# Attention with 16 heads of 64: the inverses of the row sums reach the output tile by two DMAs through DRAM instead of transposes, widening and a copy

## The chip, the cores and the metric

The kernel runs on one core of a Trainium2 chip. Its engines are named as the profile names them: PE is TensorE (matrix products), PEld its weight loads, DVE is VectorE, ACT ScalarE, POOL GpSimd and SP SyncE, which issues most DMAs. The metric is device time in microseconds (us), lower is better. Times of one kernel differ by some tenths of a per cent from run to run.

## The reference

The program is a stack of twelve layers on x of shape 8 x 256 x 128 (batch, tokens, width). The change touches the two layers that attend with 16 heads of width 64, `L2_attn` (causal) and `L3_attn` (all keys). Cut to what matters, each computes

```
s    = q @ k.T * 64**-0.5                      # per batch and head, 256 x 256; q, k, v from x
p    = exp(s - max(s)); causal layer: 0 above the diagonal
out  = (p @ v) / sum(p)                        # causal layer: / (sum(p) + 1e-8)
x    = x + concat_heads(out) @ Wo (+ bo)
```

`L3_attn` first makes latent rows of width 64 from the normalised x, makes q, k and v from them, and turns q and k by rotary tables. The change concerns the division by `sum(p)` alone.

## The kernel before

Both layers are one function, `layer_attention_heads64` (`causal` is true for `L2_attn`). It works on pairs of heads: 8 batches of 8 pairs, so 64 steps n per layer, and 128 in all. A pair fills the 128 partitions of a transposed output tile `aoT`: head r has partitions 64r to 64r+63, and the 256 queries lie along the free axis.

Every engine has its own written order: a loop over iterations n, in which it does its part of step n, then of n-1 or n-2. Engines meet by semaphores, and an instruction that waits holds up everything behind it on its engine. In iteration n:

- PE: `scores(n)` (8 matmuls, L648), `spread_inverse(n-2)` (L690), the early jobs (the q and k products of a pair two steps ahead, L614 or L622), `weigh(n-2)` (probabilities by values, L683), in the causal layer `block_later(n)` (the mask, added after the row maxima are taken, L658), the late jobs, and `turn_probs(n-1)` (transposes of the probabilities, L668). Late jobs are the V products (L631), the output products O (L634), the transposes T of the rows (L605) and the latent products C (L609). They fall on some of the eight steps of a batch, so steps differ in length.
- DVE: in the causal layer `copy_turned(n-2)` (L527); then `maxima(n)` (L521), in `L3_attn` the two rotary products of a pair (`rotc`, `rots`, L509), `invert(n-1)` (reciprocal of the row sums, L534), `combine(n-2)` (L541), and the reads of the late jobs (V copies L514, sums into x L503).
- ACT: the exponentials with their row sums (L747), `copy_spread(n-2)` (L760), in `L3_attn` the copies of the turned probabilities (L755).
- POOL: `widen(n-1)` (L450), the rotary sum (L445), normalising rows.

The row sums `ssum` and their inverses `inv` lie with queries on partitions. The output tile has queries along the free axis. Before the change the inverses get there in four operations: POOL's `widen` copies each inverse 64 times along the free axis into `rinv` (128 x 256); PE's `spread_inverse` turns the two halves of `rinv` by transposes into the second half of the PSUM bank `psOR`; ACT's `copy_spread` copies that half into `spread` in SBUF; DVE's `combine` multiplies the first half of `psOR` (the output of `weigh`) by `spread` into `aoT`. `spread_inverse` also waits for the `combine` of the step before, as both halves share the bank, and `weigh` waits for `spread_ready`.

The jobs share the two PSUM banks `psA` by turns (`bank_of`): a job waits until the engine that reads the earlier job in its bank has done so (`await_bank`). In `L3_attn` DVE's `rotc` and `rots` products free the banks of the q and k products.

SP issues the loads of the layer and those for the next layer (`fetch_next`, L101), and has nothing else to do in these layers.

Of the kernel before, what the change touches and what calls it, by code (L numbers as in the profile page):

```python
# [5 lines left out]
F32 = mybir.dt.float32  # L6
BF16 = mybir.dt.bfloat16
I32 = mybir.dt.int32
ALU = mybir.AluOpType
# [5 lines left out]
B, S, D = 8, 256, 128  # L15
# [29 lines left out]
class Model:  # L45
# [60 lines left out]
    def sb(self, name, shape, dt=F32):  # L106
        return self.ctx.enter_context(self.nc.sbuf_tensor(name, shape, dt))
# [181 lines left out]
def layer_attention_heads64(m, pre, causal):  # L289
# [35 lines left out]
    with ExitStack() as es:  # L325
# [8 lines left out]
        else:  # L334
# [11 lines left out]
        V = [sb(f"V{i}", [P, TB, H * DH]) for i in range(2)]  # L346
        negm, ssum, inv = (sb(v, [P, 4, TB, 2]) for v in ("negm", "ssum", "inv"))
        rinv = [sb(f"rinv{i}", [P, TB, 2, DH]) for i in range(3)]
# [3 lines left out]
        spread, aoT = [sb(f"spread{i}", [P, S]) for i in range(2)], [sb(f"aoT{i}", [P, NP, S]) for i in range(2)]  # L352
        psS = [ps(f"psS{i}", [P, TB, S]) for i in range(3)]
        psT = [ps(f"psT{i}", [P, 2 * S]) for i in range(2)]
        psOR = ps("psOR", [P, 2, S])
        psA = [ps(f"psA{i}", [P, 2, S]) for i in range(2)]
        names = ("v_loaded", "rope_loaded", "o_loaded", "mask_set", "pool_chain", "dve_chain", "moments", "rooted", "first_h", "h_ready", "hi_ready", "added",
                 "job_ready", "qk_ready", "s_ready", "negm_ready", "mask_done", "exp_ready", "p_turned", "prT_ready", "pv_done",
                 "inverted", "rinv_ready", "r_ready", "spread_ready", "ao_ready")
        (v_loaded, rope_loaded, o_loaded, mask_set, pool_chain, dve_chain, moments, rooted, first_h, h_ready, hi_ready, added,  # L360
         job_ready, qk_ready, s_ready, negm_ready, mask_done, exp_ready, p_turned, prT_ready, pv_done,
         inverted, rinv_ready, r_ready, spread_ready, ao_ready) = (sem(n) for n in names)
        bank_read = [sem(f"bank_read{i}") for i in range(2)]
# [15 lines left out]
        def await_bank(eng, job):  # L379
            wait(eng, read_sem(job), place[job] // 2)  # L380

        @block.sync
        def _(sp):
            if not causal:
                sp.dma_start(rope[:], d["rope"]).then_inc(rope_loaded, 16)
            sp.dma_start(wv[:], d[f"{pre}_v"]).then_inc(v_loaded, 16)
            sp.dma_start(wqk[1][:], d[f"{pre}_qk"][:, 1]).then_inc(half_loaded, 16)
            out = d[f"{pre}_Wo"] if causal else d[f"{pre}_w_out"]
            sp.dma_start(wo[:], out.rearrange("(n p) c -> p n c", p=P)).then_inc(o_loaded, 16)
            if causal:  # L390
                sp.dma_start(bo[:], rows(d[f"{pre}_bo"]).to_broadcast((P, D))).then_inc(o_loaded, 16)
            m.fetch_next(sp)

        def await_half(eng, i):
# [6 lines left out]
        def _(pool):  # L401
# [59 lines left out]
            for n in range(FIRST, LAST):  # L461
                for group in slots[n]:
                    kind, b, j = group[0]
                    if kind == "P" and not causal:
                        rotate(b, j // 2)
                if 0 <= n - 1 < NN:
                    widen(n - 1)
# [9 lines left out]
        def _(dve):  # L477
# [51 lines left out]
            def invert(n):  # L529
                dve.wait_ge(exp_ready, 2 * n + 2)  # L530
                wait(dve, rinv_ready, n - 3)
                if causal:
                    link(nc.vector.tensor_scalar(ssum[:, n % 4], ssum[:, n % 4], 1e-8, None, ALU.add))
                nc.vector.reciprocal(inv[:, n % 4], ssum[:, n % 4]).then_inc(inverted, 1)  # L534

            def combine(n):
                b, j = n // NP, n % NP
                dve.wait_ge(pv_done, n + 1)
                if j == 0 and b >= 2:
                    await_job(dve, ("O", b - 2, TB - 1))  # L540
                nc.vector.tensor_tensor(aoT[b % 2][:, j], psOR[:, 0], spread[n % 2][:], ALU.mult).then_inc(ao_ready, 1)  # L541

# [32 lines left out]
        def _(pe):  # L575
# [95 lines left out]
            def weigh(n):  # L671
                b, j = n // NP, n % NP
                if j % 4 == 0:
                    for i in range(2):
                        await_read(pe, ("V", b, 2 * (j // 4) + i))
                pe.wait_ge(spread_ready, n + 1)
                for k in range(2):
                    first = k * P if causal else 0
                    width = S - first
                    for r in range(2):  # L680
                        hd = 2 * j + r
                        pe.wait_ge(prT_ready, 2 * n + r + 1)
                        ins = nc.tensor.matmul(psOR[r * DH:(r + 1) * DH, 0, first:S], V[b % 2][:, k, hd * DH:(hd + 1) * DH], prT[n % 2][:, r, k * S:k * S + width], start=(k == 0), stop=(k == 1))  # L683
                ins.then_inc(pv_done, 1)

            def spread_inverse(n):
                pe.wait_ge(rinv_ready, n + 1)
                wait(pe, ao_ready, n)
                for t in range(TB):
                    ins = nc.tensor.transpose(psOR[:, 1, t * P:(t + 1) * P], rinv[n % 3][:, t].rearrange("p r e -> p (r e)"), m.ident[:])  # L690
                ins.then_inc(r_ready, 1)

            for n in range(FIRST, LAST):
                if 0 <= n < NN:
                    scores(n)
                if 0 <= n - 2 < NN:
                    spread_inverse(n - 2)
                for group in early[n]:
# [11 lines left out]
        def _(act):  # L710
# [45 lines left out]

            def copy_spread(n):
                act.wait_ge(r_ready, n + 1)
                wait(act, ao_ready, n - 1)
                nc.scalar.copy(spread[n % 2][:], psOR[:, 1]).then_inc(spread_ready, 1)  # L760

            for n in range(FIRST, LAST):
                if causal and n == 1:
                    scale_half(1)
                if not causal and 0 <= n - 2 < NN:
                    copy_turned(n - 2)
                if 0 <= n - 2 < NN:
                    copy_spread(n - 2)
                for group in early[n]:
# [2744 lines left out]
```

## Time and profile before

| | |
|---|---|
| times of the kernel, 3 runs | median 2207.51 us (2204.32 to 2214.64) |
| profiled execution | span 2205.0 us |
| PE busy | 1954.8 us (89%) |
| DVE busy | 1396.6 us (63%) |
| ACT busy | 1111.8 us (50%) |
| POOL busy | 672.8 us (31%) |
| DMA | 111.96 MB, mean 51 GB/s |

The span runs from the first to the last instruction of one execution, and it lies 2.5 us under the median of the three timed runs. Busy shares are averages over twelve layers with different limits. `L2_attn` runs from about 1040 to 1374 us of the span and `L3_attn` from about 1526 to 1884 us.

### The profile page before, as it was taken

What the parts mean: (1) busy time and instruction counts of PE and PEld (TensorE: products, weight loads), DVE (VectorE), ACT (ScalarE), POOL (GpSimd) and SP (SyncE); (2) the same over time, 40 slices, a digit from 0 to 9 for tenths busy, and PEclk for the clock granted to TensorE, in tenths of its full rate; (3) what the DMA queues carried; (4) which work ended last, traced back from release to release, by engine and by line L of the source; (5) the groups of instructions that cost most, each with busy time, mean ns of one, the idle gap of its engine ahead of it and who ended that gap; (6) DMA issues with size and microseconds to landing.
All of it is one profiled execution on the core that took longest, in us unless ns stands there. A gap on an engine that the chain in (4) does not pass through costs nothing. (4 is left out here: it accounts for less than half of the span.)

```text
span 2205.0 us, 37324 instructions
## 1 busy us (share of the span) xinstructions
PE 1954.8 (89%) x12447; PEld 1164.0 (53%) x12447; DVE 1396.6 (63%) x3189; ACT 1111.8 (50%) x2819; POOL 672.8 (31%) x965
## 2 busy tenths in 40 slices
PE   6779999989997788867999998887999999699996
PEld 3535455434443455645666666665666666344443
DVE  6468889745453665487666666675666665566673
ACT  4325555644431467333555554432666666266763
POOL 7453432111102441300111111734433332523312
PEclk9959999999998799888999999896999999699997
DMA  1044132088661331001000000101000000443421
GB/s 43 4 106 92 49 81 52 2 200 198 155 155 31 93 89 39 26 10 38 2 1 1 2 1 5 36 23 45 1 1 1 1 1 1 107 90 76 87 55 31
DMA packets 118059, 111.96 MB, mean 51 GB/s; under 512 B 56165, under 2 KB 93840, under 8 KB 115856
## 3 DMA queue, kind: packets, MB, share of 16 engines
q1 hardware_dynamic: 79984, 91.76, 17.4%
q0 software_dynamic: 4608, 16.78, 3.1%
q10 hardware_dynamic: 33280, 1.05, 0.7%
q8 instruction: 103, 1.69, 0.3%
q14 instruction: 84, 0.69, 0.1%
HBM read 93.36 MB, written 15.20 MB: 49 GB/s over the span
## 5 line engine op out<-in xcount | busy, mean ns | idle before, releaser
L1126 DVE TENSOR_REDUCE L_xattn_mx<-L_xattn_psS 128x1 f32<-128x512 f32 x512 | 326.3, 683 | 119.3 <-PE L_xattn_psS L1264 115.5
L1374 ACT ACTIVATE L_xattn_PT<-L_xattn_psT 128x512 f32<-128x512 f32 x512 | 283.2, 600 | 95.6 <-PE L_xattn_psT L1276 89.9
L747 ACT ACTIVATE L_attn_pr<-L_attn_psS,L_attn_negm 128x256 f32<-128x256 f32 (+1 forms) x512 | 221.9, 445 | 52.8 <-PE L_attn_psS L658 34.2
L1264 PE MATMUL L_xattn_psS<-L_xattn_KR,L_xattn_QR 72*128 72x512 bf16 x512 | 212.4, 420 | 33.2 <-DMA L_xattn_QR<-L_xattn_q_parts 16.7
L521 DVE TENSOR_REDUCE L_attn_negm<-L_attn_psS 128x2 f32<-128x512 f32 x256 | 165.0, 686 | 116.4 <-PE L_attn_psS L648 116.2
L1276 PE MATMUL L_xattn_psT<-L_xattn_QR,L_xattn_KR 75*128 75x256 bf16 x1024 | 197.8, 278 | 3.8 <-ACT L_xattn_PT L1374 1.6
L1290 PE MATMUL L_xattn_psO<-L_xattn_PT,L_xattn_V 128*32 128x256 f32 x2048 | 190.9, 394 | 3.1 <-ACT L_xattn_PT L1374 1.1
L648 PE MATMUL L_attn_psS<-L_attn_qk 64*128 64x256 f32 x1024 | 145.6, 402 | 9.3 <-ACT L_attn_pr L747 9.2
L2296 DVE TENSOR_TENSOR L_ffn_act<-L_ffn_act,L_ffn_cwb 128x512 f32<-128x512 f32 x128 | 85.1, 689 | 100.6 <-ACT L_ffn_act L2464 76.7
L445 POOL TENSOR_TENSOR L_attn_qk<-L_attn_rotc,L_attn_rots 128x512 f32<-128x512 f32 x64 | 81.1, 1267 | 209.9 <-DVE L_attn_rotc L509 160.8
L2464 ACT ACTIVATE L_ffn_act<-L_ffn_psU 128x512 f32<-128x512 f32 (+1 forms) x132 | 78.4, 597 | 131.8 <-PE L_ffn_psU L2395 127.9
L1276 PEld LDWEIGHTS L_xattn_psT<-L_xattn_QR,L_xattn_KR 75*128 75x128 bf16 x1024 | 100.4, 100 | 76.6 <-issue 11.8
L450 POOL COPY L_attn_rinv<-L_attn_inv 128x256 f32<-128x256 f32 x128 | 51.0, 398 | 283.9 <-DVE L_attn_inv L534 283.9
L2395 PE MATMUL L_ffn_psU<-L_ffn_hT,L_ffn_wup 128*128 128x512 f32 x256 | 131.6, 604 | 2.5 <-ACT L_ffn_act L2464 2.5
L1290 PEld LDWEIGHTS L_xattn_psO<-L_xattn_PT,L_xattn_V 128*32 128x32 f32 x2048 | 89.8, 112 | 80.8 <-issue 24.6
L683 PE MATMUL L_attn_psOR<-L_attn_prT,L_attn_V 128*64 128x256 f32 (+1 forms) x1024 | 125.3, 365 | 5.7 <-ACT L_attn_spread L760 5.7
L2408 PE MATMUL L_ffn_psY<-L_ffn_act,L_ffn_wdn 128*128 128x512 f32 x256 | 128.4, 594 | 0.0
L668 PE MATMUL L_attn_psT<-ident,L_attn_pr 128*128 128x128 f32 x896 | 121.3, 275 | 0.0
L668 PEld LDWEIGHTS L_attn_psT<-ident,L_attn_pr 128*128 128x128 f32 x896 | 100.1, 140 | 38.4 <-issue 31.9
L1264 PEld LDWEIGHTS L_xattn_psS<-L_xattn_KR,L_xattn_QR 72*128 72x128 bf16 x512 | 52.0, 102 | 127.3 <-DVE L_xattn_mx L1126 73.7
L760 ACT COPY L_attn_spread<-L_attn_psOR 128x256 f32<-128x256 f32 x128 | 47.7, 373 | 136.8 <-PE L_attn_psOR L690 136.8
L1128 DVE TENSOR_REDUCE L_attn_mx<-L_attn_psS 128x2 f32<-128x512 f32 x128 | 84.4, 687 | 44.1 <-PE L_attn_psS L1264 43.5
(625 smaller groups left out, 3889.2 us busy)
## 6 DMA issues: line engine op xcount, KB each, us to landing
L_ffn_cwb<-L_ffn_weights_by_expert SPq DMA_DIRECT2D x32, 512.0 KB
L_ffn_cwb<-L_ffn_weights_by_expert POOLq DMA_DIRECT2D x32, 512.0 KB, 10.0
L_xattn_KR<-L_xattn_k_parts SPq DMA_DIRECT2D x84, 192.0 KB
L_xattn_QR<-L_xattn_q_parts SPq DMA_DIRECT2D x28, 288.0 KB
L_xattn_k_parts<-L_xattn_ks SPq DMA_DIRECT2D x48, 128.0 KB, 2.4
L_attn_QR<-L_attn_q_parts SPq DMA_DIRECT2D x14, 288.0 KB
L_attn_KR<-L_attn_k_parts SPq DMA_DIRECT2D x42, 96.0 KB
L_xattn_q_parts<-L_xattn_qs SPq DMA_DIRECT2D x48, 64.0 KB, 2.1
```

Source lines behind the costliest of these rows:

```text
L521: nc.vector.tensor_reduce(negm[:, n % 4, :, r], psS[g % 3][:], AX.X, ALU.max, negate=True).then_inc(negm_ready, 1)
L648: ins = nc.tensor.matmul(psS[g % 3][:, t], qk[b % 2][at, j, 0, t * P:(t + 1) * P], qk[b % 2][at, j, 1], start=(t == 0 or not causal), stop ...
L668: ins = nc.tensor.transpose(psT[r][:, at:at + P], pr[n % 3][:, r, t, k * P:(k + 1) * P], m.ident[:])
L683: ins = nc.tensor.matmul(psOR[r * DH:(r + 1) * DH, 0, first:S], V[b % 2][:, k, hd * DH:(hd + 1) * DH], prT[n % 2][:, r, k * S:k * S + widt ...
L747: ins = nc.scalar.activation(pr[n % 3][:, r, t, 0:width], psS[(2 * n + r) % 3][:, t, 0:width], ACT.Exp, bias=negm[:, n % 4, t, r:r + 1], a ...
L1126: nc.vector.reduce_max(mx[:, b % 2, u, hd:hd + 1], psS[n % 2][:], AX.X).then_inc(s_used, 1)
L1264: ins = nc.tensor.matmul(psS[n % 2][:, i * keys:(i + 1) * keys], QR[b % NB][0:PAIR, hd, t * P:(t + 1) * P], KR[b % NB][0:PAIR, hd, :], sta ...
L1276: ins = nc.tensor.matmul(psT[n % NPS][:, k], KR[b % NB][0:ROWS, hd, kt * P:(kt + 1) * P], QR[b % NB][0:ROWS, hd, :], start=True, stop=True)
L1290: ins = nc.tensor.matmul(psO[r:r + HW, g % 2], V[b % NV][:, kt, n % H], PT[n % NPT][:, kt], start=(kt == 0), stop=(kt == NKT - 1))
L1374: nc.scalar.activation(PT[n % NPT][:, 2 * u:2 * u + 2], psT[i % NPS][:], ACT.Exp).then_inc(exp_ready, 1)
L2395: ins = nc.tensor.matmul(psU[n % 2][:], wup[:, 2 * pair:2 * pair + 2].rearrange("p e f -> p (e f)"), hT[g % 2][:], start=True, stop=True)
L2408: ins = nc.tensor.matmul(psY[g % 2][:], wdn[:, pair], act_s[n % NA][:], start=False, stop=(pair == NP - 1))
```

## The change

The inverses no longer pass POOL, PE and ACT. `widen`, `spread_inverse` and `copy_spread` are gone, with `rinv` and the second half of the PSUM bank (`psOR` becomes `psO`). SP gets a loop over the 128 steps. For each step it waits for `inverted`, sends the 128 x 4 inverses to a DRAM buffer with a first DMA, turned so that the 256 inverses of one head lie in a row; waits until that DMA has landed (`inv_staged`); and reads the two rows back with a second DMA, each row into 64 partitions of `spread` (there are now three such tiles). `invert` writes its result with the heads outermost. `combine` waits for the second DMA of its step, and it is done one iteration later and earlier within the iteration: `combine(n-3)` ahead of `maxima(n)` in place of `combine(n-2)` behind `invert(n-1)`. `weigh(n)` waits for `ao_ready` of the step before, since `combine` has to have read the bank.

```diff
-        psOR = ps("psOR", [P, 2, S])
+        psO = ps("psO", [P, S])
+        inv_dram = nc.dram_tensor(f"{pre}_inverses", (4, 2, TB, P), F32, kind="Internal").ap()
...
+        def await_spread(eng, n):
+            if n >= 0:
+                eng.wait_ge(inv_spread[n % 3], 16 * (n // 3 + 1))
...
             m.fetch_next(sp)
+            for n in range(NN):
+                sp.wait_ge(inverted, n + 1)
+                await_spread(sp, n - 3)
+                sp.dma_start(inv_dram[n % 4].rearrange("r t p -> p (r t)"), inv[:, n % 4].rearrange("p r t -> p (r t)"), allow_slow_non_contiguous=True).then_inc(inv_staged, 16)
+                sp.wait_ge(inv_staged, 16 * (n + 1))
+                wait(sp, ao_ready, n - 2)
+                src = inv_dram[n % 4].rearrange("r t p -> r (t p)")[:, None, :].to_broadcast((2, DH, S))
+                sp.dma_start(spread[n % 3][:], src).then_inc(inv_spread[n % 3], 16)
...
-            def widen(n):
-                pool.wait_ge(inverted, n + 1)
-                wait(pool, r_ready, n - 2)
-                nc.gpsimd.tensor_copy(rinv[n % 3][:], inv[:, n % 4, :, :, None].to_broadcast((P, TB, 2, DH))).then_inc(rinv_ready, 1)
...
-                nc.vector.reciprocal(inv[:, n % 4], ssum[:, n % 4]).then_inc(inverted, 1)
+                nc.vector.reciprocal(inv[:, n % 4].rearrange("p r t -> p t r"), ssum[:, n % 4]).then_inc(inverted, 1)
...
                 dve.wait_ge(pv_done, n + 1)
+                await_spread(dve, n)
...
+                if 0 <= n - 3 < NN:
+                    combine(n - 3)
                 if 0 <= n < NN:
                     maxima(n)
...
-                if 0 <= n - 2 < NN:
-                    combine(n - 2)
...
-                pe.wait_ge(spread_ready, n + 1)
+                wait(pe, ao_ready, n)
...
-            def spread_inverse(n):
-                pe.wait_ge(rinv_ready, n + 1)
-                wait(pe, ao_ready, n)
-                for t in range(TB):
-                    ins = nc.tensor.transpose(psOR[:, 1, t * P:(t + 1) * P], rinv[n % 3][:, t].rearrange("p r e -> p (r e)"), m.ident[:])
-                ins.then_inc(r_ready, 1)
...
-            def copy_spread(n):
-                act.wait_ge(r_ready, n + 1)
-                wait(act, ao_ready, n - 1)
-                nc.scalar.copy(spread[n % 2][:], psOR[:, 1]).then_inc(spread_ready, 1)
```

Two places of the order follow. On DVE in `L3_attn`, in the middle of the layer, this stood in the order before (L521 maxima, L509 rotary products, L534 reciprocal, L541 combine, L514 copies of V):

```order
L521 TENSOR_REDUCE L3_attn_negm<-L3_attn_psS0 128x2
L521 TENSOR_REDUCE L3_attn_negm<-L3_attn_psS1 128x2
L509 TENSOR_TENSOR L3_attn_rotc0<-L3_attn_psA0,L3_attn_rope 128x512
L509 TENSOR_TENSOR L3_attn_rots0<-L3_attn_psA1,L3_attn_rope 128x512
L534 RECIPROCAL L3_attn_inv<-L3_attn_ssum 128x4
L541 TENSOR_TENSOR L3_attn_aoT0<-L3_attn_psOR,L3_attn_spread0 128x256
L514 COPY L3_attn_V0<-L3_attn_psA0 128x512
L514 COPY L3_attn_V0<-L3_attn_psA1 128x512
```

At the same place of the changed kernel, where lines are some numbers higher (L548 is combine, L540 the reciprocal, L520 the copies of V):

```order
L527 TENSOR_REDUCE L3_attn_negm<-L3_attn_psS0 128x2
L527 TENSOR_REDUCE L3_attn_negm<-L3_attn_psS1 128x2
L515 TENSOR_TENSOR L3_attn_rotc0<-L3_attn_psA0,L3_attn_rope 128x512
L515 TENSOR_TENSOR L3_attn_rots0<-L3_attn_psA1,L3_attn_rope 128x512
L540 RECIPROCAL L3_attn_inv<-L3_attn_ssum 128x2x2
L520 COPY L3_attn_V0<-L3_attn_psA0 128x512
L520 COPY L3_attn_V0<-L3_attn_psA1 128x512
L548 TENSOR_TENSOR L3_attn_aoT0<-L3_attn_psO,L3_attn_spread1 128x256
L527 TENSOR_REDUCE L3_attn_negm<-L3_attn_psS2 128x2
```

The combine stood behind the reciprocal of the step after its own. It now stands at the head of the next iteration, ahead of the maxima, behind two reciprocals that are younger than its own.

On SP in `L2_attn` the loads of the layer (`wo`, `bo`) and of the next (`region1`) were the last before the branch out of the layer:

```order
L386 DMA L2_attn_wv<-in_L2_attn_v 128x1024
L387 DMA L2_attn_wqk<-in_L2_attn_qk 128x1024
L389 DMA L2_attn_wo<-in_L2_attn_Wo 128x8x128
L391 DMA L2_attn_bo<-in_L2_attn_bo 128x128
L101 DMA region1<-in_ctx_rows 128x4x96
L101 DMA region1<-in_L2_xattn_pack 128x453
L325 UNCONDITIONAL_BRANCH
```

In the changed kernel the 128 DMAs of the 64 steps follow there (the last number of a row is the length of one contiguous run of elements):

```order
L394 DMA L2_attn_wo<-in_L2_attn_Wo 128x8x128
L396 DMA L2_attn_bo<-in_L2_attn_bo 128x128
L101 DMA region1<-in_ctx_rows 128x4x96
L101 DMA region1<-in_L2_xattn_pack 128x453
L401 DMA L2_attn_inverses<-L2_attn_inv 128x4x1
L405 DMA L2_attn_spread0<-L2_attn_inverses 128x1x256
L401 DMA L2_attn_inverses<-L2_attn_inv 128x4x1
L405 DMA L2_attn_spread1<-L2_attn_inverses 128x1x256
```

The DMAs alternate: one of 512 single elements to DRAM, one of 128 rows of 256 elements back. As built, the destination of the second has 128 partitions outermost, and its source has the two heads outermost, then 64 repeats, then 256 elements.

## Rows read from the trace of the kernel before

**Rows 1.** Busy us by stretch: PE, PEld, DVE, ACT, POOL; PEclk, DMA

```profile
1050.00:1345.00 295.00, 287.59 (x2118) 200.95 (x2115) 195.33 (x467) 156.51 (x586) 43.88 (x90) 1.00 0.01 1
1560.00:1850.00 290.00, 282.90 (x2065) 184.75 (x2062) 179.17 (x373) 182.38 (x586) 112.39 (x148) 1.00 0.01 1
```

**Rows 2.** Page, costliest groups; busy us, mean ns, idle before and who ended it

```profile
L450 POOL COPY L_attn_rinv<-L_attn_inv 128x256 f32<-128x256 f32 x128 | 51.0, 398 | 283.9 <-DVE L_attn_inv L534 283.9
...
L760 ACT COPY L_attn_spread<-L_attn_psOR 128x256 f32<-128x256 f32 x128 | 47.7, 373 | 136.8 <-PE L_attn_psOR L690 136.8
```

**Rows 3.** Timeline of PE, causal layer; start, length, [idle before <- by]

```profile
1206.44 0.44 PE L690 MATMUL L_attn_psOR<-ident,L_attn_rinv 128*128 128x128 f32 x2
1206.71 1.03 PE L614 MATMUL L_attn_psA<-L_attn_hT,region 128*128 128x256 f32 x4
...
1247.83 0.44 PE L690 MATMUL L_attn_psOR<-ident,L_attn_rinv 128*128 128x128 f32 x2
```

**Rows 4.** Timeline of PE, `L3_attn`

```profile
1700.88 0.44 PE L690 MATMUL L_attn_psOR<-ident,L_attn_rinv 128*128 128x128 f32 x2
...
1705.49 0.44 PE L690 MATMUL L_attn_psOR<-ident,L_attn_rinv 128*128 128x128 f32 x2
1705.86 1.14 PE L622 MATMUL L_attn_psA<-L_attn_cT,region 64*128 64x256 f32 x8
...
1713.08 1.13 PE L631 MATMUL L_attn_psA<-L_attn_wv,L_attn_cT 64*128 64x512 f32 x4 [0.45 <-DVE L_attn_rots L509]
...
1745.31 0.44 PE L690 MATMUL L_attn_psOR<-ident,L_attn_rinv 128*128 128x128 f32 x2
```

**Rows 5.** Timeline of DVE, causal layer

```profile
1206.61 1.29 DVE L521 TENSOR_REDUCE L_attn_negm<-L_attn_psS 128x2 f32<-128x512 f32 x2 [0.16 <-PE L_attn_psS L648]
...
1208.01 0.18 DVE L534 RECIPROCAL L_attn_inv<-L_attn_ssum 128x4 f32<-128x4 f32 x1
...
1208.59 0.42 DVE L541 TENSOR_TENSOR L_attn_aoT<-L_attn_psOR,L_attn_spread 128x256 f32<-128x256 f32 x1 [0.41 <-PE L_attn_psOR L683]
```

**Rows 6.** Timeline of DVE, `L3_attn`

```profile
1708.23 0.17 DVE L534 RECIPROCAL L_attn_inv<-L_attn_ssum 128x4 f32<-128x4 f32 x1
1708.32 0.39 DVE L541 TENSOR_TENSOR L_attn_aoT<-L_attn_psOR,L_attn_spread 128x256 f32<-128x256 f32 x1
1710.20 1.29 DVE L521 TENSOR_REDUCE L_attn_negm<-L_attn_psS 128x2 f32<-128x512 f32 x2 [1.49 <-PE L_attn_psS L648]
```

**Rows 7.** Line L1361 of `L3_xattn`, and DMA queues of 1957.4:1960 (packets, MB, share)

```profile
DMA to landing us min/median/max: 2.2/2.6/4.6
...
q10 hardware_dynamic: 1040, 0.03, 18.3%
```

**Rows 8.** A 64 KB load: its issue; DMA of 1959:1961, GB/s in 40 slices

```profile
1958.72 0.35 SPq L996 DMA_DIRECT2D L_xattn_ao<-L_xattn_o_heads  x1
...
GB/s 0 0 0 0 0 0 0 0 0 0 0 0 0 0 82 61 133 205 205 144 154 174 134 21 0 0 0 0 0 0 0 0 0 0 0 0 0 0 0 0
DMA packets 144, 0.07 MB, mean 33 GB/s; under 512 B 16, under 2 KB 144, under 8 KB 144
...
q1 hardware_dynamic: 144, 0.07, 11.2%
...
L_xattn_ao<-L_xattn_o_heads SPq DMA_DIRECT2D x1, 64.0 KB, 1.8
```

**Rows 9.** DMA of 873.9:874.2 (8 rows); of 129.6:130.7 (3 rows), and its issue

```profile
DMA packets 16, 0.00 MB, mean 14 GB/s; under 512 B 8, under 2 KB 16, under 8 KB 16
...
q1 hardware_dynamic: 28, 0.03, 22.0%
...
L920 SPq DMA_DIRECT2D L_xattn_KR<-L_xattn_ones x6: 699/738/793, 123.7 to 1903.4; - x6
```

**Rows 10.** End of the causal layer: DVE's last reciprocal, PE's last output products

```profile
1365.94 0.18 DVE L534 RECIPROCAL L_attn_inv<-L_attn_ssum 128x4 f32<-128x4 f32 x1
...
1369.93 3.84 PE L634 MATMUL L_attn_psA<-L_attn_wo,L_attn_aoT 128*128 128x128 f32 x32 [0.52 <-DVE L_attn_aoT L541]
```

More of the change, by code:

```diff
@@ L346, in layer_attention_heads64 @@
         V = [sb(f"V{i}", [P, TB, H * DH]) for i in range(2)]
-        negm, ssum, inv = (sb(v, [P, 4, TB, 2]) for v in ("negm", "ssum", "inv"))
-        rinv = [sb(f"rinv{i}", [P, TB, 2, DH]) for i in range(3)]
+        negm, ssum, inv = (sb(v, [P, 4, *shape]) for v, shape in (("negm", (TB, 2)), ("ssum", (TB, 2)), ("inv", (2, TB))))
         pr = [sb(f"pr{i}", [P, 2, TB, S]) for i in range(3)]
@@ L351, in layer_attention_heads64 @@
         warm = sb("warm", [P, 1])
-        spread, aoT = [sb(f"spread{i}", [P, S]) for i in range(2)], [sb(f"aoT{i}", [P, NP, S]) for i in range(2)]
+        spread, aoT = [sb(f"spread{i}", [P, S]) for i in range(3)], [sb(f"aoT{i}", [P, NP, S]) for i in range(2)]
+        inv_dram = nc.dram_tensor(f"{pre}_inverses", (4, 2, TB, P), F32, kind="Internal").ap()
         psS = [ps(f"psS{i}", [P, TB, S]) for i in range(3)]
         psT = [ps(f"psT{i}", [P, 2 * S]) for i in range(2)]
-        psOR = ps("psOR", [P, 2, S])
+        psO = ps("psO", [P, S])
         psA = [ps(f"psA{i}", [P, 2, S]) for i in range(2)]
@@ L358, in layer_attention_heads64 @@
                  "job_ready", "qk_ready", "s_ready", "negm_ready", "mask_done", "exp_ready", "p_turned", "prT_ready", "pv_done",
-                 "inverted", "rinv_ready", "r_ready", "spread_ready", "ao_ready")
+                 "inverted", "inv_staged", "ao_ready")
         (v_loaded, rope_loaded, o_loaded, mask_set, pool_chain, dve_chain, moments, rooted, first_h, h_ready, hi_ready, added,
          job_ready, qk_ready, s_ready, negm_ready, mask_done, exp_ready, p_turned, prT_ready, pv_done,
-         inverted, rinv_ready, r_ready, spread_ready, ao_ready) = (sem(n) for n in names)
+         inverted, inv_staged, ao_ready) = (sem(n) for n in names)
+        inv_spread = [sem(f"inv_spread{i}") for i in range(3)]
         bank_read = [sem(f"bank_read{i}") for i in range(2)]
@@ L465, in _ @@
                         rotate(b, j // 2)
-                if 0 <= n - 1 < NN:
-                    widen(n - 1)
                 b, at = n // NP + 2, n % NP
@@ L530, in invert @@
                 dve.wait_ge(exp_ready, 2 * n + 2)
-                wait(dve, rinv_ready, n - 3)
+                wait(dve, inv_staged, 16 * (n - 3))
                 if causal:
                     link(nc.vector.tensor_scalar(ssum[:, n % 4], ssum[:, n % 4], 1e-8, None, ALU.add))
-                nc.vector.reciprocal(inv[:, n % 4], ssum[:, n % 4]).then_inc(inverted, 1)
+                nc.vector.reciprocal(inv[:, n % 4].rearrange("p r t -> p t r"), ssum[:, n % 4]).then_inc(inverted, 1)
             def combine(n):
@@ L538, in combine @@
                 dve.wait_ge(pv_done, n + 1)
+                await_spread(dve, n)
                 if j == 0 and b >= 2:
                     await_job(dve, ("O", b - 2, TB - 1))
-                nc.vector.tensor_tensor(aoT[b % 2][:, j], psOR[:, 0], spread[n % 2][:], ALU.mult).then_inc(ao_ready, 1)
+                nc.vector.tensor_tensor(aoT[b % 2][:, j], psO[:], spread[n % 3][:], ALU.mult).then_inc(ao_ready, 1)
             if not causal:
@@ L682, in weigh @@
                         pe.wait_ge(prT_ready, 2 * n + r + 1)
-                        ins = nc.tensor.matmul(psOR[r * DH:(r + 1) * DH, 0, first:S], V[b % 2][:, k, hd * DH:(hd + 1) * DH], prT[n % 2][:, r, k * S:k * S + width], start=(k == 0), stop=(k == 1))
+                        ins = nc.tensor.matmul(psO[r * DH:(r + 1) * DH, first:S], V[b % 2][:, k, hd * DH:(hd + 1) * DH], prT[n % 2][:, r, k * S:k * S + width], start=(k == 0), stop=(k == 1))
                 ins.then_inc(pv_done, 1)
-            def spread_inverse(n):
-                pe.wait_ge(rinv_ready, n + 1)
-                wait(pe, ao_ready, n)
-                for t in range(TB):
-                    ins = nc.tensor.transpose(psOR[:, 1, t * P:(t + 1) * P], rinv[n % 3][:, t].rearrange("p r e -> p (r e)"), m.ident[:])
-                ins.then_inc(r_ready, 1)
             for n in range(FIRST, LAST):
@@ L695, in _ @@
                     scores(n)
-                if 0 <= n - 2 < NN:
-                    spread_inverse(n - 2)
                 for group in early[n]:
@@ L766, in _ @@
                     copy_turned(n - 2)
-                if 0 <= n - 2 < NN:
-                    copy_spread(n - 2)
                 for group in early[n]:
```

## The prediction

> **What bounds the kernel now.** The busy time by stretch comes first. In the steady part of `L2_attn` (causal) PE is busy 287.6 of 295 us, in that of `L3_attn` 282.9 of 290, at a granted clock of 1.00, with the DMA engines at 1% [rows 1]. DVE has 195 and 179 us there, ACT 157 and 182, POOL 44 and 112. So PE's order sets the pace, and what other engines lose counts only when it reaches PE. Then the timelines of PE, for the length of a step. A cycle of eight steps (one batch) takes 1247.83 - 1206.44 = 41.39 us in the causal layer, 5.17 a step [rows 3], and 1745.31 - 1700.88 = 44.43 us in `L3_attn`, 5.55 a step; a step without late jobs takes 1705.49 - 1700.88 = 4.61 us [rows 4]. Last the DMA rows, for what a small transfer takes from issue to landing [rows 7 to 9].
>
> **What goes away.** POOL's widening (51.0 us) and ACT's copy (47.7 us), 128 times each, waited for others far longer than they worked [rows 2] on engines that have room [rows 1]; I count them at nothing. PE loses two transposes a step. The next job starts 0.27 us after the first of them in the causal layer (1206.71 - 1206.44) [rows 3] and 0.37 us in `L3_attn` [rows 4]: 17 us and 24 us over 64 steps. The 24 are not all to be had. The V products wait 0.45 us for DVE's rotary products to free the bank [rows 4]; that DVE work starts with the maxima of scores that come no earlier within the step, so the two V steps of eight gain nothing. The O, T and C jobs behind `weigh` (three steps) use the same banks. I take half, 12 us (ends: 9, the three plain steps, and 24). In the causal layer the combine (0.42 us) now stands ahead of the maxima, where the gap behind a V copy is 0.16 us [rows 5]: 0.26 us in four steps of eight at most, 8 us in all; since the mask job that waits for the maxima has a little room I take 4. PE alone would thus give 17 - 4 + 12 = 25 us.
>
> **What is added: one spread.** First DMA, 512 single elements to DRAM, not in the trace. The nearest is a scatter of 1024 pieces of 32 bytes; it lands in 2.2 us at best, 2.6 in the median. Its packets cost 18.3% x 16 engines x 2.6 us / 1040 = 7.3 ns each on an engine [rows 7]. Half the pieces save 32 x 7.3 ns = 0.23 us: 2.0 us (ends 1.8 and 2.6).
>
> Second DMA, 128 rows of 1 KB. A 64 KB load of 128 rows of 512 bytes shows its first bytes 0.98 us after its issue (slice 15, 1959.70), its last at about 1960.18, and is in after 1.8 us, 0.35 later. It uses 16 x 11.2% x 2 us = 3.58 us of engine time; less 16 end marks, 27 ns a row [rows 8]. Between 32 bytes at 7.3 and 512 at 27 ns a line gives 48 ns for 1 KB. What matters is how many engines share the 128 rows. The end marks tell the number: 16 for 128 rows [rows 8], 8 for a transfer of 8 rows. A load whose destination has 3 rows outermost and whose source has 48 kept 22% of 16, some three engines, busy: the smaller count ruled [rows 9]. Our destination has 128 rows outermost, the source two heads. I take two engines: 64 x 48 ns = 3.1 us. The 3-row load also paid 0.73 us of issue against 0.35 [rows 8, 9], so the first bytes come 0.98 + 0.38 = 1.36 us after the issue. The DMA takes 1.36 + 3.1 + 0.35 = 4.8 us. Its upper end is the piece price of the 3-row load, 22% x 16 x 1.1 us / 28 = 138 ns [rows 9], 8.8 us for 64; its lower end is sixteen engines, 0.4 us.
>
> Whether source or destination decides, rows 9 leave partly open, for there the small side was the destination. The Trainium skill (DMA: Bandwidth & Descriptors, on why a DMA increments its semaphore by 16) says that the engines are the largest number up to 16 that divides the outermost counts of both sides, and warns of a leading broadcast; by that rule it is two and the time forecast below, and without it sixteen and the first rival's.
>
> With 0.1 us for SP to wake twice and 0.05 us for DVE, from inverse to usable spread: 0.1 + 2.0 + 0.1 + 4.8 + 0.05 = 7.05 us.
>
> **Who waits for it.** The combine blocks DVE; behind it are the maxima, hence the exponentials, PE's mask job, and in `L3_attn` the rotary products whose banks the V job awaits. In `L3_attn` the inverse is done at 1708.40, and a combine of 0.39 us must start by 1709.76 so as not to push the maxima of 1710.20: 1.36 us [rows 6]. Its combine comes one step later still, so in the shortest place there are 1.36 + 4.61 - 2 x 0.37 = 5.2 us. The V step behind two short steps is then 1.85 us late, and PE already waits there: 8 batches, 15 us. Elsewhere steps are longer.
>
> **The queue's own cycle.** Both DMAs go through SP's queue. The scatter of the next step has pieces on the same two engines, and they stand behind the 64 rows of the spread ahead. From the first bytes of one spread to those of the next: 3.1 us of rows, 1.0 us for the scatter from its first piece to its landing (2.0 less about 1.0 ahead of the first piece, as in rows 8), 0.1 us for SP, 1.36 us to the first bytes: 5.56 us. No step can be shorter in the mean. The trace does not show a small DMA behind a long one in such a pair; the rival B is that it does not wait. The Trainium skill (same page, on queues and rings) has each engine consume one queue's descriptors in order, which would hold the scatter; no row here shows it.
>
> **Sum.** Causal layer: the cycle rules, (5.56 - 5.17) x 64 = +25 us; PE's gain is swallowed. `L3_attn`: the cycle equals the old mean step, so the end is 0 from below; from above the late V steps cost 15 and PE gives 12, and two short steps in a row fall behind the cycle by up to 1.3 us more each; I take +6 (ends 0 and +15). At the end of each layer nothing hides the chain: the last inverse is out at 1366.12, the spread would be there at 1373.2, and the output products began at 1369.93 right behind the last combine [rows 10]: 3 us, twice, +6. In all 25 + 6 + 6 = +37 us on a span of 2205.0 us, 2242. The median of the runs lies 2.5 us above the span, so 2244 us, 1.7% slower. With 2.9 to 3.6 us for the rows, the cycle is 5.36 to 6.06 us and the case's own range 2225 to 2305.
>
> **Rivals.**
> A, sixteen engines share the rows. The spread takes 0.98 + 0.4 + 0.35 = 1.7 us, the chain 4.0 us, within the 5.2; nothing waits, and the tail (1366.12 + 4.0 against 1369.93) costs nothing. PE's 25 us remain: 2180 us of span, 2182. For it: 16 marks on every 128-row load [rows 8]; against it: the 3-row load [rows 9].
> B, two engines, but the scatter is not held behind the rows. The causal layer then has a loop of two steps: chain 7.05, combine 0.42, maxima to inverse 1208.19 - 1206.61 = 1.58 [rows 5], some gaps: 9.1 us, 4.56 a step, under PE's 4.9; it gains 13. `L3_attn` +3, the ends +6: -4 us, 2203. For it: SP, DMA engines and DVE are nearly idle here [rows 1]; against it: one queue.
> C, each row costs more on two engines that fetch one DRAM row again and again. At 70 ns the cycle is 6.9 us: (1.75 + 1.4) x 64 = +202 us, 2407; at 138 ns 11.3 us and some 760 us. For it: the 3-row load; against it: that load wrote into single partitions.
>
> **Chances.** Forecast 0.55, A 0.20, B 0.18, C 0.07. About 0.5%, 11 us, is what a measurement of this kernel can tell from no change. A is faster; B is within it; forecast and C are slower, with a hundredth from the forecast's low edge given to faster for PE gains larger than half: faster 0.21, same 0.18, slower 0.61. The range from 2178 to 2305 takes in A, B and the forecast's own.
>
> **What would show it.** Right: rows of the second DMA with 4.5 to 5.5 us to landing and two end marks; DVE idle ahead of the combine, ended by that DMA, in most causal steps; causal steps near 5.5 us on average with PE waiting at the mask job; V steps of `L3_attn` longer. A shows 16 marks, some 2 us to landing, and steps shorter by 0.27 to 0.37 us. B shows 5 us to landing, yet causal steps under 5 us. C shows landings beyond 6 us. I am wrong in the base if the first DMA takes over 3 us, or if the granted clock in these layers leaves 1.00 as PE idles.

## The result, and the profile after

The changed kernel takes 2816.5 us (median of 4 runs, 2812.64 to 2818.26) against 2208.57 us before: a ratio of 1.2743, 95% interval 1.2712 to 1.2775. It is slower by 608 us. The forecast was 2244 us with a range up to 2305: the side was right, the size was not. Its profiled execution has a span of 2814.0 us.

The combines count the steps. The view by stretch for line L548 (us, DVE busy and count, PEclk, DMA share, GB/s):

```profile
1100.00:1600.00 500.00, 21.63 (x51) 0.81 0.08 14
1900.00:2400.00 500.00, 20.81 (x49) 0.79 0.08 14
```

A causal step now takes 500 / 51 = 9.8 us and one of `L3_attn` 500 / 49 = 10.2 us, in place of 5.17 and 5.55 [rows 3, 4]. The granted clock, 1.00 before [rows 1], is 0.8 in the mean, between its two levels of 1.2 and 2.4 GHz, while PE is busy 355 and 352 us of 550 in the two layers and waits for the rest. The page's groups name the waits (busy, mean ns, idle before and who ended it):

```profile
L690 PE MATMUL L_attn_psO<-L_attn_prT,L_attn_V 128*64 128x256 f32 (+1 forms) x1024 | 179.8, 489 | 446.8 <-DVE L_attn_aoT L548 446.8
...
L548 DVE TENSOR_TENSOR L_attn_aoT<-L_attn_psO,L_attn_spread 128x256 f32<-128x256 f32 x128 | 54.3, 424 | 654.7 <-DMA L_attn_spread<-L_attn_inverses 612.6
```

PE's weigh waits for the combine, and the combine for the spread, 612.6 us in all (before, DVE idled 32.9 us ahead of it): of the size of the loss. The timelines of SP and of DVE show one such step in the causal layer:

```profile
1300.50 0.51 SPq L405 DMA_DIRECT2D L_attn_spread<-L_attn_inverses  x1
1301.11 0.42 SPq L401 DMA_DIRECT2D L_attn_inverses<-L_attn_inv  x1
1309.30 0.51 SPq L405 DMA_DIRECT2D L_attn_spread<-L_attn_inverses  x1
1311.14 0.35 SPq L401 DMA_DIRECT2D L_attn_inverses<-L_attn_inv  x1
```

```profile
1309.20 0.42 DVE L548 TENSOR_TENSOR L_attn_aoT<-L_attn_psO,L_attn_spread 128x256 f32<-128x256 f32 x1 [8.79 <-DMA L_attn_spread<-L_attn_inverses]
1309.54 1.28 DVE L527 TENSOR_REDUCE L_attn_negm<-L_attn_psS 128x2 f32<-128x512 f32 x2
1310.74 0.16 DVE L539 TENSOR_SCALAR L_attn_ssum<-L_attn_ssum 128x4 f32<-128x4 f32 x1
1310.93 0.18 DVE L540 RECIPROCAL L_attn_inv<-L_attn_ssum 128x4 f32<-128x4 f32 x1
```

SP issues the first DMA (L401) at 1301.11 and can issue its spread (L405) only at 1309.30. That is the price that I had put at 2.0 us: line L401 has from issue to landing

```profile
DMA to landing us min/median/max: 7.6/8.3/9.8
```

The combine at 1309.20 waited for a spread issued at 1300.50; in [rows 5] it waited 0.41 us, for PE. Behind it stand the maxima and the reciprocal (1310.93), which SP needs for the next first DMA (1311.14).

The very first DMA of the layer has the queue to itself. The DMA view of 1041:1051 (GB/s in 40 slices of 0.25 us):

```profile
GB/s 0 0 0 0 0 0 0 6 2 0 0 0 0 0 0 0 0 0 0 0 0 0 0 0 0 0 0 0 0 66 0 0 0 0 0 0 0 0 0 0
DMA packets 529, 0.02 MB, mean 2 GB/s; under 512 B 528, under 2 KB 528, under 8 KB 528
...
L_attn_inverses<-L_attn_inv SPq DMA_DIRECT2D x1, 2.0 KB, 8.9
```

Its 512 pieces and 16 end marks (the last packet of each engine, which counts up the semaphore) are sent between 1042.75 and 1043.25 (the 66 is a load of code). It was issued at 1041.85, so it landed at 1050.75: for 7.5 us no byte of it moves, and it has not landed. The pieces are sent as fast as I had counted; what is late is their landing. I read this as late receipts of the writes; the trace has no event for a receipt. The Trainium skill (DMA: Bandwidth & Descriptors, Anatomy of one DMA, told there for DMAs that GpSimd issues) puts most of a DMA's fixed cost of about 2 us into the receipt of the write, heaviest for HBM. This row, of a DMA that SP issued, has more than three times as much between its last byte and its landing.

### The profile page after: what moved, and what is told of

It is laid out like the page before. It is cut to its first block and busy times, and to the rows that moved or that the text cites. A ratio compares the mean times of both kernels' runs of the same rounds, so it can differ in the third digit from the quotient of the medians.

```text
span 2814.0 us, 36798 instructions
## 1 busy us (share of the span) xinstructions
PE 2116.9 (75%) x12191; PEld 1275.1 (45%) x12191; DVE 1390.9 (49%) x3189; ACT 1068.0 (38%) x2691; POOL 626.6 (22%) x837
## 5 line engine op out<-in xcount | busy, mean ns | idle before, releaser
L690 PE MATMUL L_attn_psO<-L_attn_prT,L_attn_V 128*64 128x256 f32 (+1 forms) x1024 | 179.8, 489 | 446.8 <-DVE L_attn_aoT L548 446.8
L548 DVE TENSOR_TENSOR L_attn_aoT<-L_attn_psO,L_attn_spread 128x256 f32<-128x256 f32 x128 | 54.3, 424 | 654.7 <-DMA L_attn_spread<-L_attn_inverses 612.6
L690 PEld LDWEIGHTS L_attn_psO<-L_attn_prT,L_attn_V 128*64 128x64 f32 x1024 | 83.3, 177 | 529.1 <-DVE L_attn_aoT L548 365.2
L675 PEld LDWEIGHTS L_attn_psT<-ident,L_attn_pr 128*128 128x128 f32 x896 | 142.8, 184 | 63.2 <-issue 51.0
L655 PE MATMUL L_attn_psS<-L_attn_qk 64*128 64x256 f32 x1024 | 168.8, 454 | 2.6 <-ACT L_attn_pr L745 2.0
L675 PE MATMUL L_attn_psT<-ident,L_attn_pr 128*128 128x128 f32 x896 | 168.6, 347 | 0.0
L655 PEld LDWEIGHTS L_attn_psS<-L_attn_qk 64*128 64x128 f32 x1024 | 104.8, 220 | 42.9 <-issue 29.8
```

The lines of the kernel that those rows point to most:

```text
L655: ins = nc.tensor.matmul(psS[g % 3][:, t], qk[b % 2][at, j, 0, t * P:(t + 1) * P], qk[b % 2][at, j, 1], start=(t == 0 or not causal), stop ...
L675: ins = nc.tensor.transpose(psT[r][:, at:at + P], pr[n % 3][:, r, t, k * P:(k + 1) * P], m.ident[:])
L690: ins = nc.tensor.matmul(psO[r * DH:(r + 1) * DH, first:S], V[b % 2][:, k, hd * DH:(hd + 1) * DH], prT[n % 2][:, r, k * S:k * S + width], ...
```

## The experiments

Each run changes the changed kernel. The runs came in three sets; `before` measured 2201.69, 2209.61 and 2208.16 us beside them. The last two runs below were timed four times, the others once.

**How the pieces lie in DRAM.** Five runs change where the first DMA writes. All but the first of them read two rows of a weight in the second DMA, and so leave out the inverses; the line for it is

```diff
-                src = inv_dram[n % 4].rearrange("r t p -> r (t p)")[:, None, :].to_broadcast((2, DH, S))
+                src = d[f"{pre}_v"][0:2, None, 0:S].to_broadcast((2, DH, S))
```

Pieces of 16 bytes:

```diff
+                sp.dma_start(inv_dram[n % 4].rearrange("r t p -> (r t p)").rearrange("(p x) -> p x", x=2 * TB), inv[:, n % 4].rearrange("p r t -> p (r t)")).then_inc(inv_staged, 16)
```

> The first DMA writes the inverses in 128 pieces of 16 bytes in place of 512 of 4 bytes, in the order in which they lie, so the second DMA spreads wrong values; all else, the waits too, stays. Theory P (the price is in the receipts of small writes to DRAM: the trace of after has the pieces of the first scatter out within 0.4 us of their start, and the end marks 5.5 to 7.6 us later, some 14 ns for each of 512): a quarter of the pieces costs 1.8 us in place of 7.3, the DMA lands in about 3 us where it stands alone and 4 to 5 behind the rows of the spread ahead, a step falls from 9.5 to 9.9 us to about 6, the total to 2280 to 2400 us. Rival R (the two engines of the spread are what holds the scatter): the pieces on those two engines still stand behind 64 rows, landing stays at 8 us, the total at 2750 to 2820. Rival L (shared 64-byte lines are what is slow, not small pieces): a line is shared by 4 pieces in place of 16, a landing between 3 and 5 us, not told from P here.

Pieces of 4 bytes, 64 bytes apart:

```diff
+        apart = nc.dram_tensor(f"{pre}_apart", (4, 2, TB, P, 16), F32, kind="Internal").ap()
+                sp.dma_start(apart[n % 4].rearrange("r t p x -> p (r t) x")[:, :, 0], ...
```

> The first DMA writes its 512 pieces of 4 bytes 64 bytes apart, each in a line of its own, to a buffer that nobody reads; the second DMA spreads two rows of a weight in place of the inverses, so the values are wrong. Waits and counts stay. Theory P (each small write has its price): landing stays near 8 us, total 2750 to 2820 us. Rival L (writes that share a line are done one after another): landing falls to 2 to 3 us alone, 4 to 5 behind the rows, total 2250 to 2400 us. Rival R (two engines of the spread hold it): unchanged, as P; the lone first scatter tells P from R, 8.9 us by P, under 3 by R.

Pieces of 4 bytes, 16 bytes apart:

```diff
+        apart = nc.dram_tensor(f"{pre}_apart", (4, 2 * TB, P, 4), F32, kind="Internal").ap()
+                sp.dma_start(apart[n % 4, :, :, 0].rearrange("a p -> p a"), ...
```

> As the run with each piece in a line of its own, but the 512 pieces of 4 bytes lie 16 bytes apart, in the order of the changed kernel: 4 pieces a line, all from one engine, coming apart in time as an engine goes through its partitions. Values spread are a weight's. Theory L1 (0.45 us a piece of a line): a lone landing of 2.8 to 3.6 us, total 2220 to 2290 us. Two engines on one line being the cause: under 2 us alone, total 2205 to 2235 us. Pieces of one line coming apart in time being the cause: above 2.5 us alone.

Pieces of 4 bytes, 8 bytes apart:

```diff
+        apart = nc.dram_tensor(f"{pre}_apart", (4, P, 2 * TB, 2), F32, kind="Internal").ap()
+                sp.dma_start(apart[n % 4, :, :, 0], ...
```

> The first DMA writes its 512 pieces of 4 bytes 8 bytes apart, the four of a partition side by side, so that a 64-byte line gets 8 pieces, all from one DMA engine; nobody reads them, and the second DMA spreads two rows of a weight. So far a lone first scatter landed in 8.9 us with 16 pieces of 4 bytes a line from two engines, in 1.8 us with one a line, and in 1.5 us with 4 pieces of 16 bytes a line. Theory L1 (the receipts are late in proportion to the pieces of a line, some 0.45 us for each): a lone landing of 4 to 5.5 us, total 2300 to 2500 us. Theory L2 (they are late where two engines write one line, or where consecutive pieces of a line come apart in time): a lone landing under 2 us, total 2205 to 2235 us.

Dense, in the order of the partitions:

```diff
+        loose = sb("loose", [P, 4, 2, TB, 2])
+                sp.dma_start(inv_dram[n % 4].rearrange("r t p -> (r t p)").rearrange("(p x) -> p x", x=2 * TB), loose[:, n % 4, :, :, 0].rearrange("p r t -> p (r t)"), ...
```

> The 512 pieces of 4 bytes are dense again, 16 to a 64-byte line as in the changed kernel, but in the order of the partitions, so that the four pieces of a partition lie side by side and the 16 of a line come from one DMA engine, one after another (DVE writes the inverses with gaps, so that they leave as single elements). Nobody reads them; the spread takes two rows of a weight. Lone landings so far: 8.9 us with 16 a line from two engines, 3.7 and 4.8 with 8 from one, 2.4 with 4, 1.8 with 1. If the number of small pieces on a line decides: 7 us or more alone, total 2650 to 2850 us. If two engines on one line, or pieces of a line coming far apart in time, make the price: under 4 us alone, total 2210 to 2420 us.

Measured, with the landing of the first DMA of each layer (causal, then `L3_attn`), which no spread precedes, from its issue to the last of its end marks:

| pieces | pieces in 64 bytes | lone landings us | all landings, min / median / max | total us |
|---|---|---|---|---|
| 4 bytes, dense, in the order of the heads (changed kernel) | 16 | 8.9, 9.1 | 7.6/8.3/9.8 | 2816.5 |
| 4 bytes, dense, in the order of the partitions | 16 | 7.3, 7.3 | 7.3/8.5/10.6 | 2763.15 |
| 4 bytes, 8 apart | 8 | 3.7, 4.8 | 3.4/5.1/6.8 | 2402.11 |
| 4 bytes, 16 apart | 4 | 2.4, 2.4 | 2.0/3.1/4.3 | 2224.75 |
| 4 bytes, 64 apart | 1 | 1.8, 1.8 | 1.7/2.8/4.3 | 2210.91 |
| 16 bytes side by side | 4 | 1.5, 1.6 | 1.4/2.7/4.4 | 2224.54 |

The two ends of the table in SP's timeline, dense in the order of the partitions and then 64 bytes apart:

```profile
1049.27 0.61 SPq L402 DMA_DIRECT2D L_attn_inverses<-L_attn_loose  x1
1056.60 0.61 SPq L406 DMA_DIRECT2D L_attn_spread<-in_L_attn_v  x1
```

```profile
1046.62 0.38 SPq L402 DMA_DIRECT2D L_attn_apart<-L_attn_inv  x1
1048.44 0.60 SPq L406 DMA_DIRECT2D L_attn_spread<-in_L_attn_v  x1
```

The same 512 pieces of 4 bytes land in 1.8 us when each has 64 bytes to itself, and the total falls by 606 us. The sending makes no difference: in every layout of 4-byte pieces the lone DMA's are out within 0.4 us. So theory P (each small write has its price: 2750 to 2820 us expected with 64 bytes apart) and rival R (the rows on two engines) both fall. Neither the number of pieces nor their size alone decides either: the run dense in the order of the partitions and the one with pieces of 16 bytes write the same bytes to the same places, in 512 pieces and in 128, and land in 7.3 and 1.5 us. What the landing follows is how densely pieces of 4 bytes lie in DRAM.

Against 1.8 us with one piece in 64 bytes, 4 add 0.6, 8 add 1.9 and 3.0, 16 add 5.5 in the order of the partitions. The 0.45 us a piece that I expected (L1) had given 2.8 to 3.6 us for four. The order matters less: 8.9 and 9.1 us against 7.3 alone, but 8.3 against 8.5 in the median of all. What the expectations say of one engine or two on a line is my own count; the trace does not name the engine of a partition, so that part stays open. So does the unit: 64 bytes is what I counted in, and the spacing also stretches what one DMA writes from 2 KB to 32 KB, so no run tells a line of 64 bytes from a larger stretch. What the memory does there was not found out.

**The two DMAs apart.** First DMA alone (the second and its waits are gone, combine multiplies by ones), and second alone (the first and its waits are gone, and its source is the weight's rows):

```diff
-                sp.dma_start(spread[n % 3][:], src).then_inc(inv_spread[n % 3], 16)
-                await_spread(dve, n)
+                link(nc.vector.memset(tile[:], 1.0))
```

> The first DMA of the changed kernel alone, with SP's wait for its landing and DVE's for a landing three steps back (invert); the second DMA is left out, and combine multiplies by ones and waits for no DMA. If the first DMA's landing by itself sets the step: 8.3 to 9 us a step in both layers, total 2620 to 2720 us. If it is the pair that costs (rows behind the scatter, the spread's mark, combine's wait): steps near PE's own 4.9 and 5.2 us, total 2180 to 2250 us. What is left to the 2816 us of the changed kernel is what the spread's wait adds.

```diff
-                sp.dma_start(inv_dram[n % 4].rearrange("r t p -> p (r t)"), ...
-                sp.wait_ge(inv_staged, 16 * (n + 1))
-                wait(dve, inv_staged, 16 * (n - 3))
```

> The second DMA alone, on two engines as in the changed kernel, from two rows of a weight, issued as soon as the inverses are there; the first DMA is left out with its waits, so the values are not the inverses. By the prediction's own working without the cycle: spread usable 5 us after the inverse, within the 5.2 us that the shortest place leaves; PE's gain remains, total 2175 to 2195 us. If the rows on two engines alone held DVE: above 2200 us.

They took 2615.51 and 2170.82 us. By its combines (47 in 400 us) a step takes 8.5 us with the first DMA alone, and DVE shows why; the waits of 1060:1500 (us in total, times, longest) have

```profile
DVE L_attn_ssum L535 <- DMA L_attn_inverses<-L_attn_inv: 262.7, 51, 6.7
```

That is `invert`'s wait for the landing four steps back, of the DMA that last read its buffer: with one DMA at a time every 8.5 us, four buffers do not help. The second DMA alone hides: its combines wait for it 15.6 us in 128 steps (group of the page):

```profile
L545 DVE TENSOR_TENSOR L_attn_aoT<-L_attn_psO,L_attn_spread 128x256 f32<-128x256 f32 x128 | 52.6, 411 | 15.6 <-DMA L_attn_spread<-in_L_attn_v 15.6
```

Against 2208: -37 us for the spread alone, 445 us more for the first DMA in its place (2615.51 - 2170.82), and another 201 us for both (2816.5 - 2615.51). By SP's timeline of the changed kernel, 188 us lie between the issue of a spread and that of the next first DMA, 126 times. In 55 of these it is SP's own issue, 0.6 us (1300.50 to 1301.11); in 71 the next inverse is not there yet, and it is 2.2 us in the mean (1309.30 to 1311.14). So of the 201 some 77 us are issue and 112 us late inverses.

An inverse is late when a combine ahead of it on DVE is, and that waits for a spread. The changed kernel's spread of 1300.50 was sent by 1305.5, yet ended DVE's wait only at 1309.20, with the first DMA issued behind it. The DMA view of 1304.3:1309.3 (slices of 0.125 us) shows the last bytes in the tenth:

```profile
GB/s 49 49 49 49 33 25 17 25 9 1 0 0 0 0 0 0 0 0 0 0 0 0 0 0 0 0 0 0 0 0 0 0 0 0 0 0 0 0 0 0
```

The trace's semaphore events have the spread's two end marks at 1305.41 and 1309.11, and the last of the first DMA at 1309.28. Over all 128 spreads, the last mark came some 0.5 us after the last row in 55 and 1.9 to 7.0 us after it in 73; with pieces 64 bytes apart, or of 16 bytes, it was under 1 us in all 128. Where the mark was late, the first DMA two steps on was late too in 69 of 72 steps; where it was not, in 2 of 52. So while dense pieces have not landed, the marks of another transfer can be held. The Trainium skill (DMA: Bandwidth & Descriptors, Queues, rings and completion order) says that the semaphore increment lands only after every earlier write of that DMA engine. The first DMA was issued after the spread whose mark is late, so that rule alone does not account for this trace; the cause of the late mark stays open.

**Another place, and more engines.** The inverses staged in SBUF, by four DMAs of 128 pieces:

```diff
+                for r in range(2):
+                    for t in range(TB):
+                        sp.dma_start(stage[r:r + 1, n % 4, t * P:(t + 1) * P], inv[:, n % 4, r, t:t + 1], allow_slow_non_contiguous=True).then_inc(inv_staged, 16)
```

> The inverses go to two rows of SBUF in place of DRAM: four DMAs a step, one for each head and half, each of 128 pieces of 4 bytes, and the spread reads those rows. Same pieces, same two engines for the spread. Theories P and L (the price is in DRAM's handling of writes of 4 bytes): the fourth lands about 2 us after its issue, 3.4 us after the first; a step is then bounded by issue and rows, about 3.4 + 1.4 + 3.1 us less overlap, 6 to 7.5 us, total 2300 to 2500 us. If small writes are as slow into SBUF: 8 to 9 us for the four, total 2800 or more. Rival R: no gain beyond noise, 2800 or more.

2663.45 us, and it tells less than it was meant to. The landing is 1.9 us at best, but a new price took the old one's place: issue.

```profile
1308.34 5.64 SPq L403 DMA_DIRECT2D L_attn_stage<-L_attn_inv  x4
1315.50 0.59 SPq L407 DMA_DIRECT2D L_attn_spread<-L_attn_stage  x1
1316.82 5.62 SPq L403 DMA_DIRECT2D L_attn_stage<-L_attn_inv  x4
```

SP needs 1.4 us for each of these in place of 0.36, so a step is 5.6 us of issue and the rest of the chain, 8.5 us.

The spread by head, its 64 repeats outermost, with the first DMA as it was:

```diff
+                for r in range(2):
+                    src = inv_dram[n % 4, r:r + 1].rearrange("r t p -> r (t p)").to_broadcast((DH, S))
+                    sp.dma_start(spread[n % 3][r * DH:(r + 1) * DH], src).then_inc(inv_spread[n % 3], 16)
```

> The spread is issued as two DMAs, one for each head, with the 64 repeats outermost, so that sixteen engines share the rows; the scatter stays as it is. Rival R (rows on two engines hold the scatter): landing of the scatter falls to 2 to 3 us, nothing waits, total 2180 to 2210 us. Theories P and L: the scatter lands in 8 us still; a step is scatter 8.3 + 0.1 + two issues 0.8 us = 9.2 us, since the spread's own mark no longer stands behind the scatter and DVE is free; 9.2 against 9.5 and 9.9 is 19 + 45 us less, total 2730 to 2780 us. End marks of a spread: 16 for each half.

2865.83 us: slower than the changed kernel, where I expected 2730 to 2780. The scatter's price stays, as P and L said (8.4 us from one first DMA at 1300.31 to its spread at 1308.69). The spread's landing, median 3.5 us, reaches 9.0 us, and the combine still waits for it, 665.8 us in all. Probably more marks can now be late, sixteen for each half; that was not taken apart.

**Both prices taken away.** DVE turns the inverses in 32 x 32 blocks, so that each row holds 32 of one head, and the first DMA writes 128 pieces of 128 bytes:

```diff
+                link(nc.vector.reciprocal(wide[:, n % 2, 0:2 * TB].rearrange("p (r t) -> p t r", r=2), ssum[:, n % 4]))
+                nc.vector.transpose(turned32[:, n % 4], wide[:, n % 2]).then_inc(inverted, 1)
...
+                sp.dma_start(blocks[n % 4].rearrange("c g i -> g c i"), turned32[:, n % 4]).then_inc(inv_staged, 16)
```

with the spread on two engines, and then by head on sixteen:

> DVE turns the inverses in 32 x 32 blocks before they leave (a transpose of 128 x 32 and a wait of DVE on itself each step), so the first DMA writes 128 pieces of 128 bytes, each in lines of its own; the spread is as in the changed kernel, two engines. The result is the full computation. Theory L (lines shared by small pieces are the price): the first DMA lands in 1.5 to 1.8 us alone, 2.5 to 4.5 behind rows; steps are near 5.0 and 5.4 us as in the runs whose first DMA landed that fast (2211 and 2225 us); total 2200 to 2240 us. If the first DMA's landing is late for another reason that those runs took away with the right values, 2400 us and more. By the forecast's cycle of 5.56 us a step: 2244 us.

> As the run before it, with the spread in two DMAs, one for each head, 64 repeats outermost, over sixteen engines. Rival A of the prediction: nothing waits any more and PE's own 25 us remain: 2175 to 2195 us, causal steps near 4.85 us, PE idle before weigh (on the output tile) gone. If the spread over two engines cost nothing beside the scatter's receipts: as the run before it within 5 us. If end marks of sixteen engines behind the next first DMA hold DVE, as they did where the scatter was slow: slower than the run before it.

2227.0 us (ratio 1.0084 to before, interval 1.0056 to 1.0113) and 2182.35 us (0.9887, 0.9865 to 0.9909; 2180.76 to 2183.3). The second is 1.1% below the kernel before, its interval clear of 1, and leaves nothing of the computation out. The first DMA lands in 2.0 us alone. The combine's waits, two engines first:

```profile
L550 DVE TENSOR_TENSOR L_attn_aoT<-L_attn_psO,L_attn_spread 128x256 f32<-128x256 f32 x128 | 53.9, 421 | 95.0 <-DMA L_attn_spread<-L_attn_blocks 91.2 <-issue 3.3
```

```profile
L551 DVE TENSOR_TENSOR L_attn_aoT<-L_attn_psO,L_attn_spread 128x256 f32<-128x256 f32 x128 | 52.6, 411 | 23.0 <-DMA L_attn_spread<-L_attn_blocks 22.9
```

and PE's timeline on sixteen, eight steps apart in each layer:

```profile
1205.36 0.87 PE L694 MATMUL L_attn_psO<-L_attn_prT,L_attn_V 128*64 128x256 f32 x8
...
1245.37 0.87 PE L694 MATMUL L_attn_psO<-L_attn_prT,L_attn_V 128*64 128x256 f32 x8
...
1701.36 1.08 PE L694 MATMUL L_attn_psO<-L_attn_prT,L_attn_V 128*64 128x256 f32 x8
...
1743.10 1.08 PE L694 MATMUL L_attn_psO<-L_attn_prT,L_attn_V 128*64 128x256 f32 x8
```

A causal cycle takes 40.01 us (41.39 before [rows 3]), one of `L3_attn` 41.74 (44.43 [rows 4]). In the causal layer PE sets the pace again, 287.22 of 295 us busy, clock 1.00 (in `L3_attn` 268.69 of 290, 282.90 before [rows 1]):

```profile
1050.00:1345.00 295.00, 287.22 (x2076) 198.21 (x2076) 208.76 (x541) 139.37 (x546) 20.07 (x31) 1.00 0.11 31
```

## Why the prediction was wrong

- **First DMA: the step that failed.** "2.0 us (ends 1.8 and 2.6)" for 512 single elements to DRAM, from a scatter of 1024 pieces of 32 bytes [rows 7]. It measured 8.3 us. The price of a piece on an engine was right (the pieces are out in 0.4 us, and where each had 64 bytes to itself the landing was 1.8 us). That the landing can be more than pieces times price was left out: [rows 7] show pieces of 32 bytes, and nothing of 4-byte pieces that lie side by side. The upper end should have been open, and C put the risk of a dearer piece on the second DMA alone. The prediction did name a first DMA above 3 us and a clock below 1.00 as what would break it; both came. A step of the changed kernel is this landing, 8.3 us, and the 1.5 us in the mean from the spread's issue to the next first DMA.
- **Second DMA: two engines, 48 ns a row.** It held where the first DMA was quick: with pieces 64 bytes apart the rows take 2.8 us and the last mark is there 4.6 us after the issue (medians; 3.1 and 4.8 in the prediction). In the changed kernel these are 3.5 and 8.7 us. The spread streams at 49 GB/s, 1 KB in 42 ns on each of two engines, and has two end marks. Given to sixteen engines it is worth 45 us (2227.0 - 2182.35) once the first DMA is quick; the forecast lay 62 us above A. The rule of the Trainium skill (DMA: Bandwidth & Descriptors, on why a DMA increments its semaphore by 16) gave two engines; the trace agrees, with two marks for this spread, and with sixteen for each half once 64 repeats stand outermost.
- **The queue's own cycle, 5.56 us: mechanism right where the first DMA is quick, size too long.** The first DMA is held behind the rows: where each piece has 64 bytes to itself it lands in 1.8 us alone and 4.3 us behind a spread. At the end of a layer SP runs such a cycle with no wait for an inverse:

```profile
1363.76 0.53 SPq L406 DMA_DIRECT2D L_attn_spread<-in_L_attn_v  x1
1364.39 0.42 SPq L402 DMA_DIRECT2D L_attn_apart<-L_attn_inv  x1
1368.71 0.53 SPq L406 DMA_DIRECT2D L_attn_spread<-in_L_attn_v  x1
```

  It takes 4.95 us. Rows were sized at 3.1 us in place of 64 x 42 ns = 2.7, and the rest of the 0.6 us is what I counted of the first DMA behind the rows. 4.95 is under the causal step of 5.17 us, so the term of +25 us would not have come even with a quick first DMA: that run stood 9 us above before in its set, nearer to B's time than to the forecast, for another reason than B's. In the changed kernel the rows do not set the step: its first DMA takes 8.9 us alone and 8.3 in the median behind rows. That the change is slower was thus forecast for a cause that did not decide it.
- **The ends of the layers, +6 us in all.** Too small: with a quick first DMA and two engines, the last combine of the causal layer starts 9.9 us after its last reciprocal (1367.93 to 1377.81), against 3.5 us before (1365.94 [rows 10] to 1369.45): 6 us more (DVE's turning is in them), where I had 3 for a layer. Part of it is a slip: the sum set the spread's arrival, 1373.2, against the output products (1369.93) and not against the last combine. The +6 us of late steps in `L3_attn` were not measured apart; that kernel stands 17 us above before in all.
- **PE's gain, 25 us: near in the total, wrong in its parts.** With the waits gone, the causal layer gains (41.39 - 40.01) x 8 = 11 us where I had 13 (17 - 4), and `L3_attn` (44.43 - 41.74) x 8 = 22 where I took 12. The two V steps gain nothing, as I said: 6.12 us each before, 5.95 and 6.29 now. But the three plain steps gain 0.6 us each in place of 0.37, and the O, T and C steps, which my lower end left out, 0.3 each. Of these 33 us the total shows 27 (2209.61 - 2182.35), DVE's turning and the ends of the layers paid; with the spread alone it was 37.
- **Rival A** (2182 us) is the kernel with both prices gone, 2182.35 us. That the two agree to a microsecond is luck, as the parts of the gain were others and DVE's turning is in the measured time. It was not what the change does, as its spread runs on two engines.

## What to carry to other kernels

Before a transposing DMA to DRAM, ask how densely its small pieces will lie: look at issue to landing of a lone one, not at its packets. Transpose on chip so that each piece is a run, or set the pieces apart (64 bytes were enough here). Only then split a broadcast read so that all engines share its rows: done alone it made this kernel slower (2865.83 us). When a price is bounded from rows, check that the rows share the layout of the new transfer and not only its piece count; otherwise leave the bound open.

## What was not expected of the hardware

- 512 writes of 4 bytes to DRAM that lie dense land 7.3 to 9.1 us after issue with no spread ahead of them, though they are sent within 0.4 us; 64 bytes apart they land in 1.8 us, and the same bytes in 128 dense pieces of 16 bytes in 1.5 us.
- End marks of a transfer whose bytes are long through can come late while another transfer, issued after it, has not landed: 1309.11 for rows that ended by 1305.5, and 1.9 to 7.0 us late in 73 of 128 spreads.
- SP needs 1.4 us to issue a DMA that gathers 128 single elements into one row of SBUF, against 0.36 us for 512 elements to DRAM.
